# VectorE's product one state later in the scan, z at the change of steps, weight folding beside the first projections, and dispatched rows in eight buffers

**Trace summary.** The page is one execution under the profiler, slowest core; times in us unless marked ns, Lnnn a source line. Parts: engine busy times, 40 slices in busy tenths (PEclk is TensorE's granted clock), DMA queues, the critical chain, the costliest instruction groups (busy, mean ns, idle before and its releaser), DMA issues.

```text
span 3501.8 us, 40505 instructions; the slowest of 8 cores (3477.7 to 3501.8 us)
## 1 busy us (share of the span) xinstructions
PE 3025.8 (86%) x14224; PEld 1470.1 (42%) x14224; DVE 1346.4 (38%) x1832; ACT 1149.9 (33%) x1519; POOL 942.5 (27%) x627
## 2 busy tenths in 40 slices
PE   4578899999866899999989787784898999999899
PEld 2123333333832355555534332232733555555344
DVE  6257777877532211111112335566422111111122
ACT  3357787887311122222211122221312222222111
POOL 0146566665045311111128200000022011111173
PEclk9789999999578999999989988896599999999999
DMA  9899967720845588898864200001011899999662
GB/s 185 117 136 141 142 113 111 117 45 8 146 153 171 193 290 317 311 319 310 321 216 128 84 37 0 1 0 74 33 40 70 288 310 319 309 318 310 238 195 102
DMA packets 112707, 588.22 MB, mean 168 GB/s; under 512 B 10331, under 2 KB 34203, under 8 KB 91003
## 3 DMA queue, kind: packets, MB, share of 16 engines
q0 software_dynamic: 37040, 406.15, 44.2%
q1 hardware_dynamic: 51838, 167.37, 15.1%
q10 hardware_dynamic: 23632, 12.12, 1.5%
HBM read 557.95 MB, written 156.95 MB: 204 GB/s over the span
## 4 chain that ended last, share of the span: by engine, by line
PE 76%; DVE 8%; DMA 6%; issue 4%; ACT 2%; POOL 2%; another core or an unknown queue 1%; SPq 0%; DVEq 0%; ACTq 0%; POOLq 0%
PE psum L973 12%; PE psum L1155 9%; PE psum L1139 9%; PE psum L1127 9%; PE psum L584 9%; PE psum L989 6%; PE psum L1362 5%; PE psum L822 3%; DMA DIAG<-dgd 3%; PE psum L1157 2%; PE psum L1141 2%; PE psum L831 2%; PE psum L1386 1%; PE psum L1104 1%; PE psum L553 1%
## 5 line engine op out<-in xcount | busy, mean ns | idle before, releaser
L973 PE MATMUL psum<-XNT,FWR 128*128 128x512 bf16 x2048 | 475.9, 396 | 108.1 <-DVE PRB L1032 73.7
L759 POOL TENSOR_TENSOR RING<-RING,CBT 128x1024 f32<-128x1024 f32 x160 | 340.2, 2138 | 254.4 <-ACT RING L652 228.4
L584 PE MATMUL psum<-RING,DIAG 128*128 128x512 f32 x640 | 328.5, 639 | 85.9 <-POOL RING L759 53.9
L1172 ACT ACTIVATE HB<-psum,RT 128x256 bf16<-128x256 f32 x368 | 175.2, 476 | 609.4 <-PE psum L1127 600.5
L973 PEld LDWEIGHTS psum<-XNT,FWR 128*128 128x128 bf16 x2048 | 206.7, 101 | 374.0 <-issue 152.6
L1155 PE MATMUL psum<-FWR,HB 128*128 128x512 bf16 x1472 | 349.2, 380 | 0.0
L1139 PE MATMUL psum<-FWR,XST 128*128 128x512 bf16 x1472 | 349.2, 380 | 0.0
L1127 PE MATMUL psum<-XST,FWR 128*128 128x256 bf16 x2944 | 333.5, 274 | 3.3 <-DVE XST L1186 3.1
L1051 POOL DMA_INDIRECT FWR<-w1b,RTI x46 | 43.5, 946 | 1073.7 <-DVE RT L919 581.6
L1186 DVE COPY XST<-psum 128x1024 bf16<-128x1024 bf16 x92 | 59.3, 686 | 708.5 <-PE psum L1104 708.5
L692 DVE SCALAR_TENSOR_TENSOR RING<-psum,CF,RING 128x1024 f32<-128x1024 f32 x256 | 320.3, 1278 | 12.3 <-ACT RING L638 11.9
(11 more groups left out here) (180 smaller groups left out, 3356.4 us busy)
## 6 DMA issues: line engine op xcount, KB each, us to landing
yd<-YS SPq DMA_DIRECT2D x92, 512.0 KB
FWR<-swb SPq DMA_DIRECT2D x12, 2048.0 KB, 18.7
XSL<-xsd SPq DMA_DIRECT2D x46, 512.0 KB
w1b<-fW POOLq DMA_DIRECT2D x8, 2048.0 KB, 24.6
w3b<-fW POOLq DMA_DIRECT2D x8, 2048.0 KB, 25.2
w2b<-fW POOLq DMA_DIRECT2D x8, 2048.0 KB, 24.9
WFB<-bW SPq DMA_DIRECT2D x32, 512.0 KB
swb<-fSw POOLq DMA_DIRECT2D x6, 2048.0 KB, 52.6
```

The source lines that it names most:

```text
L584: m = e.matmul(PS[0][:, j * 512:(j + 1) * 512], stationary, what[:, j * 512:(j + 1) * 512], start=first, stop=last)
L759: po.inc(e.tensor_tensor(r[:, :], r[:, :], CBT[:, i * 1024:(i + 1) * 1024], ALU.mult), "p", q)
L973: mm = e.matmul(bank(2 * m + ic % 2), w[m][:, kc * 1024 + ic * 128:kc * 1024 + (ic + 1) * 128], XNT[:, kc * 2048 + tc * 512:kc * 2048 + (t ...
L1172: ac.inc(e.activation(HB[t % 2][:, hc * TILE:(hc + 1) * TILE], bank(2 + hc % 2)[:, 0:TILE], AF.Silu, bias=RT[:, B1S + t * 8 + hc:B1S + t * ...
```

**Timings so far.**

| what | before |
|---|---|
| median of 3 runs | 3516.35 us (3509.47 to 3578.56) |
| profiled execution | 3503.4 us, span of the slowest core 3501.8 us |
| PE (TensorE) busy | 3025.8 us, 86% |
| DVE (VectorE) busy | 1346.4 us, 38% |
| ACT (ScalarE) busy | 1149.9 us, 33% |
| POOL (GpSimd) busy | 942.5 us, 27% |
| chain that ended last | PE 76%, DVE 8%, DMA 6%, issue 4% |
| stage one | about 0 to 152 us |
| scan | 152 to 875 us |
| first feed-forward layer | 875 to 2008 us, its first shared half from 978.8 to 1222.4 us |
| attention | 2008 to 2435 us |
| second feed-forward layer | 2435 us to the end |
| one fold on GpSimd | 2.34 us |
| last chunk of x loaded (GpSimd waits for it) | 42.8 us |

**Reference program.**

```python
# 1: the scan over states (no recurrence over time: h_prev is state_init)
lifted  = tanh(relu(x @ Wl1 + bl1) @ Wl2 + bl2)
x_trans = relu(concat([x, lifted]) @ Wf1 + bf1) @ Wf2 + bf2
Bm, Cm  = x_trans @ W2 + b2, x_trans @ W3 + b3
delta   = softplus(x_trans @ W1 + b1)
dB      = delta[..., :, None] * Bm[..., None, :]
dA      = exp(-celu(delta[..., :, None] * A))
h_new   = dA * state_init + x_trans[..., None] * dB
output  = einsum('bln,bldn->bld', Cm, h_new)
# 2 and 4: mixture of experts, a routed part and a shared part
idx     = two best of softmax(xt @ gate_w.T)
y       = sum over chosen e of (silu(xs @ w1[e].T + b1[e]) @ w2[e].T + b2[e]) * (xs @ w3[e].T + b3[e])
z       = (silu(xt @ sw1.T) * (xt @ sw2.T)) @ sw3.T
# 3: attention over the 4 batches at each position, 32 heads; qkv * gamma, out * linear_alpha, out * linear_gamma
```

**Modification.**

- In the scan, VectorE's product of a state comes after the middle of celu three states on, where it came after that of two states on.
- TensorE computes z(0) and z(1) ahead of the scan and z(k+2) at the end of step k, where it computed z(k+1) after the second state of step k.
- No cast is issued in stage one; the 27 casts follow in the scan, from its ninth state on. The slots are cleared at state 144. The wait for C's stores is no longer part of the end of stage one, and that for the folded weights is.
- All 32 folds stand in stage one: GpSimd does eight ahead of each of its four small sums (A_BC).
- XSB has eight buffers for four. VectorE makes its dispatch rows between products, and not all ahead of a chunk's.
- In both halves of the shared expert, the down projection of a chunk comes after the up projections of the next, with two buffers for the products.

```diff
-        XSB = [at(f"XSB{i}", [128, 1024], BF16, offset=G + 16384 + 2048 * i) for i in range(4)]
-        PRB = at("PRB", [128, 4096], BF16, offset=G + 24576)
+        XSB = [at(f"XSB{i}", [128, 1024], BF16, offset=G + (16384 if i < 4 else -8192) + 2048 * i) for i in range(8)]
+        PR0 = at("PR0", [128, 4096], BF16, offset=G + 24576)
+        PR1 = at("PR1", [128, 4096], BF16, offset=G + 8192)
+        PR2 = at("PR2", [128, 4096], BF16, offset=G + 16384)
+        PRB = [[PR0, PR1], [PR0, PR2]]
...
+            ld_al.inc(e.dma_start(out=WFB[1][:, :], in_=bass.AP(dr["bA"], 0, [[0, 128], [1, 1024]])), "all")
+            scales(2)
+            load(0)
+            load(1)
+            for u in range(32):
+                e.wait_ge(po.sem, po.of("fold", u))
+                st_wf[u % 2].inc(e.dma_start(out=dr["wab"][:, FOLDS[u] * 1024:(FOLDS[u] + 1) * 1024], in_=WOB[u % 2][:, :]), u)
+                if u % 8 == 7 and u < 31:
+                    scales((0, 1, 3)[u // 8])
+                if u < 30:
+                    load(u + 2)
...
+            e.wait_ge(ld_wf[u % 2].sem, ld_wf[u % 2].of(u))
+            if u > 1:
+                e.wait_ge(st_wf[u % 2].sem, st_wf[u % 2].of(u - 2))
+            po.inc(e.tensor_tensor(WOB[u % 2][:, :], WFB[u % 2][:, :], WSC[:, :], ALU.mult), "fold", u)
...
             ld_bi.inc(e.dma_start(out=BI[:, 256:384], in_=dr["fB23"][:, :]), "all")
+            fold_sync(e)
             e.wait_ge(ve.sem, ve.of("bias_rows", 3))
             for h in range(3):
...
-            for b in range(CASTS_FIRST):
-                cast_block(e, b)
             for j in range(4):
+                for u in range(8 * j, 8 * j + 8):
+                    fold_gpsimd(e, u)
                 e.wait_ge(ac.sem, ac.of("cm", j))
                 if j > 0:
                     e.wait_ge(te.sem, te.of("bcsum", j - 1))
...
         def a1_stored(e):
-            e.wait_ge(st_c[0].sem, st_c[0].of(0))
-            e.wait_ge(st_c[1].sem, st_c[1].of(1))
             e.wait_ge(st_bi.sem, st_bi.of("all"))
+            for b in range(2):
+                e.wait_ge(st_wf[b].sem, st_wf[b].of(30 + b))
...
             e.wait_ge(ld_a1.sem, ld_a1.of("all"))
             z(0)
             xt(0)
+            z(1)
             for k in range(16):
...
                         if i < 5:
-                            spread(16 * k + DVE_N[i + 1])
-                        elif k < 15:
+                            spread(k, i + 1)
+                        elif i == 5 and k < 15:
                             xt(k + 1)
                         add(RING[q % RING_A], ID32, n == 0, n == N16 - 1, "acc", q)
                     if n == 0 and k > 0:
                         turn(k - 1)
-                    if n == 1 and k < 15:
-                        z(k + 1)
                     if n == 2:
                         if k > 0:
                             e.wait_ge(ve.sem, ve.of("xadd", k - 1))
                         else:
                             e.wait_ge(ve.sem, ve.of("t1", 0))
-                        spread(16 * k + DVE_N[0])
+                        spread(k, 0)
+                if k < 14:
+                    z(k + 2)
             turn(15)
...
-            n = SLOTS * TILE * 8 // 256
-            e.wait_ge(ve.sem, ve.of("zero"))
-            st_z.inc(e.dma_start(out=bass.AP(dr["xsd"], 0, [[n * 256, 128], [256, n], [1, 256]]),
-                                 in_=ZB[:, :].unsqueeze(1).to_broadcast([128, n, 256])), "all")
+            def clear_slots():
+                n = SLOTS * TILE * 8 // 256
+                e.wait_ge(ve.sem, ve.of("zero"))
+                st_z.inc(e.dma_start(out=bass.AP(dr["xsd"], 0, [[n * 256, 128], [256, n], [1, 256]]),
+                                     in_=ZB[:, :].unsqueeze(1).to_broadcast([128, n, 256])), "all")
...
                 ac.inc(e.activation(RING[q % RING_A][:, :], RING[q % RING_A][:, :], AF.Exp, bias=1.0), "g", q)
                 if q % 16 == 8 and q < 240:
                     delta(q // 16 + 1)
+                if q == 144:
+                    clear_slots()
...
+            def product(q):
+                e.wait_ge(te.sem, te.of("cb", q))
+                e.wait_ge(ac.sem, ac.of("g", q))
+                r = RING[q % RING_A]
+                ve.inc(e.scalar_tensor_tensor(r[:, :], r[:, :], cf(C_ST + (q // 16 % NCK) * 16 + q % 16), PS[2][:, :],
+                                              ALU.mult, ALU.mult), "p", q)
...
                     mid(q + 2)
-                if n in DVE_N:
-                    e.wait_ge(te.sem, te.of("cb", q))
-                    e.wait_ge(ac.sem, ac.of("g", q))
-                    r = RING[q % RING_A]
-                    ve.inc(e.scalar_tensor_tensor(r[:, :], r[:, :], cf(C_ST + (k % NCK) * 16 + n), PS[2][:, :],
-                                                  ALU.mult, ALU.mult), "p", q)
+                if (q - 1) % 16 in DVE_N:
+                    product(q - 1)
                 if n == 0 and k > 0:
                     copy_out(k - 1)
                     first_term(k)
...
-            b = CASTS_FIRST
+            b = 0
...
-                if n % 8 == 0 and k != 7 and (k != 6 or n == 0) and b < 27:
+                if n % 8 == 0 and q > 0 and k != 7 and (k != 6 or n == 0) and b < 27:
                     cast_block(e, b)
                     b += 1
...
+            for tc in range(4):
+                up(tc)
+                if tc > 0:
+                    down(tc - 1)
+            down(3)
             te.mark("wdone", f, 72 * h + 2)
...
-                        if q >= 4:
-                            e.wait_ge(st_xs[q % 4].sem, st_xs[q % 4].of(f, q - 4))
-                        ac.inc(e.activation(XSB[q % 4][:, :], xt_(i), AF.Identity, bias=LNB[:, 192 + i:193 + i],
+                        if q >= 8:
+                            e.wait_ge(st_xs[q % 8].sem, st_xs[q % 8].of(f, q - 8))
+                        ac.inc(e.activation(XSB[q % 8][:, :], xt_(i), AF.Identity, bias=LNB[:, 192 + i:193 + i],
                                             scale=LNB[:, 160 + i:161 + i]), "xs", f, q)
...
+            def add(tc):
                 for d in range(8):
                     i = 4 * tc + d // 2
...
+            for tc in range(4):
+                for ic in range(8):
+                    u = tc * 8 + ic
+                    if h == 0 and ic % 2 == 0:
+                        i = 4 * tc + ic // 2
+                        q = 2 * i
+                        if q >= 8:
+                            e.wait_ge(st_xs[q % 8].sem, st_xs[q % 8].of(f, q - 8))
+                        ve.inc(e.tensor_scalar(XSB[q % 8][:, :], xt_(i), LNB[:, 144 + i:145 + i], LNB[:, 176 + i:177 + i],
+                                               ALU.mult, ALU.add), "xs", f, q)
+                    e.wait_ge(te.sem, te.of("up", f, h, u, 1))
+                    e.wait_ge(ac.sem, ac.of("silu", f, h, u))
+                    if tc > 1 and ic == 0:
+                        e.wait_ge(te.sem, te.of("down", f, h, (tc - 1) * 8 - 1))
+                    ve.inc(e.tensor_tensor(PRB[h][tc % 2][:, ic * 512:(ic + 1) * 512], SIL[:, (u % 2) * 512:(u % 2 + 1) * 512],
+                                           bank(2 + ic % 2), ALU.mult), "prod", f, h, u)
+                if tc > 0:
+                    add(tc - 1)
+            add(3)
...
-                st_xs[q % 4].inc(e.indirect_dma_start(
+                st_xs[q % 8].inc(e.indirect_dma_start(
                     out=dr["xsd"][:, :], out_offset=bass.IndirectOffsetOnAxis(ap=slot_row(q), axis=0),
-                    in_=XSB[q % 4][:, :], in_offset=None), f, q)
+                    in_=XSB[q % 8][:, :], in_offset=None), f, q)
                 if q == 3:
                     gate_gpsimd(e, f)
-                if f == 0:
-                    fold_gpsimd(e, q)
```

More of the change, by code:

```diff
@@ L27 @@
 DVE_N = (4, 6, 8, 10, 12, 14)
-CASTS_FIRST = 5
 O_X = 8320
@@ L126, in build_once @@
         BIS = [at(f"BIS{i}", [128, 128], BF16, offset=P + 59904 + 256 * i) for i in range(6)]
+        WFB = [at(f"WFB{i}", [128, 1024], F32, offset=P + 36864 + 4096 * i) for i in range(2)]
+        WOB = [at(f"WOB{i}", [128, 1024], BF16, offset=P + 45056 + 28672 * i) for i in range(2)]
+        WSC = at("WSC", [128, 1024], F32, offset=P + 69632)
         FWR = [at(f"FWR{i}", [128, 8192], BF16, offset=S0 + 16384 * i) for i in range(4)]
@@ L141, in build_once @@
         YG = [at(f"YG{i}", [128, 1024], F32, offset=G + 4096 * i) for i in range(4)]
-        WFB = [at(f"WFB{i}", [128, 1024], F32, offset=G + 4096 * i) for i in range(2)]
-        WSC = at("WSC", [128, 1024], F32, offset=G + 8192)
-        WOB = [at(f"WOB{i}", [128, 1024], BF16, offset=G + 12288 + 2048 * i) for i in range(2)]
         B23 = at("B23", [24, 2048], BF16, offset=G + 40960)
@@ L195, in build_once @@
         ld_b23 = Sig(ctx, nc, "expert_biases_loaded", values, 16)
-        st_xs = [Sig(ctx, nc, f"rows{i}_dispatched", values, 16) for i in range(4)]
```

(63 more changed lines are left out.)

**Forecast.** TensorE was taken to set the scan's pace. Scan steps 35, freer start 28, folds -13 and shared halves 93 sum to 143 us, rounded up for a steadier clock: 3516 - 146 = 3370 us, range 3325 to 3425.

**Effect.** Run time went down by 1.0%.

The changed kernel takes 3473.53 and 3479.22 us, where the kernel before takes 3509.47 to 3516.35 us. The ratio is 0.9897 with an interval of 0.9867 to 0.9927: faster by 1%, within 2% of the kernel before, and over 100 us slower than the 3370 us forecast. All times from here on leave out the executions in which the cores of a die ran at a lower granted clock and took some per cent longer (two of the changed kernel's four; with them the medians are 3539.12 and 3514.33 us).

The account below looks back on a forecast made before the run.

Parts of the forecast that it names:

- a relief of the scan's start: Scan start: clearing the slots later, with casts out of stage one, should remove row and diagonal waits, an estimated 28 us.
- a loss of 13 us: Stage one: 32 folds ahead of GpSimd's sums, at 3.7 us each, end near 165 us, costing about 13 us.
- 35 us from shorter steps: Scan: z covers the copy-out wait at each change of steps, about 2.3 us less a step, 15 x 2.3 = 35 us.
- 28 us from a freer start: Scan start: step 0's waits for rows of C (14.09 us and a shorter one) and later diagonal waits go.
- VectorE's later product: Scan: the later product keeps VectorE from waiting for its broadcast; no size of its own within the 35 us.
- The waits for diagonals: Scan: later waits for diagonals should go with step 0's row waits, together an estimated 28 us.
- the forecast of 29 us: Second feed-forward layer, shared expert's first half: from 211.2 us to 182 us, a gain of 29 us.
- the 182 us forecast for them after: Both second shared halves: from 187.2 us to 182 us, as the later down projection hides its wait, 5 + 5 us.
- 54 us: First feed-forward layer, shared expert's first half: from 243.6 us to 190 us, a gain of 54 us.
- eight buffers and a down projection one chunk late: Shared expert: dispatches no longer hold up the next product and the down projection hides its wait, 93 us in all.
- The forecast's other outcome, 3575 us: Folds take 7.5 us each, stage one ends 132 us late, scan gain absent, half the shared gain lost; slower 0.02.

**Why the prediction was wrong.**

The forecast was 3370 us (3325 to 3425), faster by over 2% with a chance of 0.91; measured were 3473.53 and 3479.22 us and a ratio of 0.9897. Its direction was right, its size was not: of some 169 us gained, 142 us were lost again.

**The main cause is the clearing of the slots, moved to state 144, which held the next stage for 89.24 us.** The slots are cleared by one DMA. The prediction named its move only as a relief of the scan's start, and its sum has no term for it at the other end. It never asked who waits for this DMA: the first norm of the first feed-forward layer's gate does. With the clearing put back to the start of the scan and nothing else, the kernel took 3386.08 and 3388.14 us, some 88 us less. On one core of a run of the changed kernel with four dispatch buffers the clearing landed in time: that core waited 3.43 us and took 3373.5 us, where the slowest waited 87.84 us and took 3470.9 us. In the changed kernel it was issued at 575 us into engines that casts filled to the end of the scan (its landing took 388.4 us), and with about 8% left at 880 us it fell beside three more casts and a load of weights, where it moved 66 packets of 512 bytes in 20 us against 11601 in 20 us after the scan's last cast was through. The same late clearing in the kernel before, whose casts are over sooner, landed in 183.8 us and cost nothing (ratio 0.9957). So the late clearing doesn't cost this by itself, nor do the casts in the scan: it takes the casts carried to the end of the scan and the late clearing together. That the casts are the partner is read from the queues, not from a run with only them put back.

**The folds in stage one cost four times what was forecast.** The prediction took 3.7 us for a fold, an end near 165 us and a loss of 13 us. A fold (the scaling of one piece of the attention weights on GpSimd) took 4.5 us (2.34 us of work, the rest mostly waits for two load buffers and three reloads of the scales), the last sum came at 194.53 us where it had been at 127.95 us, and the scan's first addition 52.5 us later. It also compared the end of the folds with the start of the scan's first work (152.58 us), which had been late for another reason: bias rows that landed 68.2 us after their issue, beside the five casts. The change takes this away as well; without casts in stage one they landed in 1.5 us. Against a stage one without the folds' loads and products the loss is 64 us at the first addition (157.95 against 221.84 us) and some 66 us in the time (3406.28 to 3412.04 us without them). The mechanism, sums queued behind folds on GpSimd, was right; its size was not.

**The scan's gain was nearly right in size, and half right in its reasons.** Forecast were 35 us from shorter steps and 28 us from a freer start, 63 us; measured are 56.8 us, from 709.5 to 652.7 us. z, the projection that gives delta for a coming step, carries 34.3 us of it by its place at the change of steps: with z put back the stretch took 684.5 us against 650.2 us, and TensorE's waits for the copy-out rose from 2.0 to 24.9 us. The prediction gave VectorE's later product a part in this; with the product put back the stretch was 648.7 us, so its part is nil. VectorE's waits for its broadcast did go, from 66.4 to 3.5 us, but TensorE sets the pace, and TensorE's waits for those products rose from 24.4 to 35.1 us. At the start, TensorE's waits for GpSimd's products after its first addition fell from 22.8 us to none, close to the rest of the gain. The waits for diagonals, which were to go too, stayed (8.6 and 7.3 us). The prediction laid the start's waits to the five casts in stage one; with those left there and only the clearing moved they fell to 1.2 us, so the casts don't cause them without the clearing beside them.

**The shared halves gained 112 us, not 93.** These are the halves of the shared expert in the two feed-forward layers. In the second layer's first half the forecast of 29 us met 30.0 us, and in the two second halves 10 us met 10.5 us. That the latter met is in part luck: the 187.2 us that the forecast took for a second half run 13.7 us beyond its end, and the halves took 178.0 and 180.5 us before, less than the 182 us forecast for them after. The first layer's first half gained 71.4 us in place of 54 us. Of the two reasons given, eight buffers and a down projection one chunk late, the first was wrong: with four buffers in the new order the two first halves took 168.7 and 166.8 us, the same as with eight, and the whole kernel 3472.71 and 3474.91 us. Some 20 us of the first layer's gain can be the folds' leaving, by their share in the chain of work before (8.6% of 240 us), which the forecast didn't count. The order of work carries the rest; whether through the later down projection or through the rows made between products stays open.

The forecast's other outcome, 3575 us, is not the sum of its terms either: 3516 + 132 us, less half of the 93 us, is 3602 us.

Sum of the forecast and of the traces, in us: scan -63 and -57, stage one +13 and +52, shared halves -93 and -112, wait for the clearing 0 and +89.

**What to carry to other kernels.**

Before a DMA is moved later, look for who waits for its end, and for what is queued beside it until then: here a transfer of small packets gave way to those with large ones beside it, and 4 us of remaining work took 83 us. Put such a transfer where large transfers are few or where nobody waits for long. Work placed "beside" a stage on an idle engine is only beside it if nothing the stage needs stands behind it in that engine's order; and an independent projection placed in the wait at the change of steps was worth 2.3 us a step, while more buffers were worth nothing once TensorE had other work to do meanwhile. A wait that goes on an engine that doesn't set the pace (here 63 us of VectorE's) buys nothing.

**What the runs showed of the hardware that was not expected.**

The time from issue to landing of the same clearing was 331.8 us at the start of the scan, 388.4 us at state 144 beside continuing casts, and 183.8 us at state 144 where the casts ended soon after.
